# Two graph layers: the fourth chunk of q and k behind the third at a step's end, statistics and masks moved up, and the norm row sent as 16-byte pieces

### What does this kernel compute?

```
h = relu(layernorm(x))
alpha = softmax(relu((h Wq0)(h Wk0)^T) * (adj != 0), axis=1)
x = x + alpha (h W0)
h = relu(layernorm(x))
q, k, v = h Wq + bq, h Wk + bk, h Wv + bv        # 16 heads of 32
attn = softmax(where(adj == 0, -inf, q k^T / sqrt(32)), axis=-1)
x = x + (attn v) Wo + bo
```

### What does the change do?

The q and k of chunk 3 are computed directly behind those of chunk 2: in the prologue for pair 0, and at the end of each step for the next pair. ScalarE's copy of them with the bias moves along, and its `copy_t(n, 0)` goes behind the two `att_hi`. The waits on PSUM banks follow. On VectorE the layer-0 statistics of pair g+2 go from behind the masks to the beginning of the step, ahead of the first masked scores, and in the first step `normalise(g, 4)` goes behind `norm_apply`. The reciprocal deviation is written into the variance's place beside the mean, so that one transfer of 16-byte pieces (mean and reciprocal deviation of two graphs) replaces the two of 4-byte pieces. The row comes back in the order node, graph, which, and is read with a stride of 16 bytes, by one instruction for each graph where there was one for both. Its write now stands ahead of the adjacency's loads in the queue and its read ahead of the store.

```diff
-    norm_rows = nc.dram_tensor("norm_rows", [2, PAIR, P], F32)
+    norm_rows = nc.dram_tensor("norm_rows", [P, PAIR, 2], F32)
-        rstd = sb("rstd", [P, 2, PAIR])
-        norm_row = sb("norm_row", [P, 2, PAIR, P])
+        norm_row = sb("norm_row", [P, P, PAIR, 2])
+        def row_of(w, b):
+            return norm_row[:, :, b, w:w + 1].rearrange("p n w -> p w n").to_broadcast([P, C, P])
...
-                sp.dma_start(norm_rows[0].rearrange("b n -> n b"), mean_var[:, 0, :, 0],
-                             allow_slow_non_contiguous=True).then_inc(row_out, 16)
-                sp.dma_start(norm_rows[1].rearrange("b n -> n b"), rstd[:, 0],
-                             allow_slow_non_contiguous=True).then_inc(row_out, 16)
+                sp.dma_start(norm_rows[:], mean_var[:, 0]).then_inc(row_out, 16)
...
                     load_x(g + 2, parity)
                     load_xT(g + 2)
+                    write_norm(g + 2)
                     load_adj(g + 2)
-                    write_norm(g + 2)
+                    read_norm(g + 2)
                 if prev:
                     store(g - 1, 1 - parity)
-                if more2:
-                    read_norm(g + 2)
... GpSimd
-                pool.tensor_tensor(rstd[:, which], var_eps[:, which], minus_half[:],
+                pool.tensor_tensor(mean_var[:, which, :, 1], var_eps[:, which], minus_half[:],
...
-                pool.tensor_tensor(xT_sb[:].rearrange("p c b n -> p c (b n)"),
-                                   xT_sb[:].rearrange("p c b n -> p c (b n)"),
-                                   norm_row[:, 0:1].rearrange("p w b n -> p w (b n)").to_broadcast([P, C, PAIR * P]),
-                                   ALU.subtract).then_inc(xT_centred, 1)
+                for b in range(PAIR):
+                    last = pool.tensor_tensor(xT_sb[:, :, b], xT_sb[:, :, b], row_of(0, b), ALU.subtract)
+                last.then_inc(xT_centred, 1)
... ScalarE
             place_qk(0, 2)
+            place_qk(0, 3)
             def step(g, prev, more, more2):
-                if prev and more:
-                    copy_t(n, 0)
                 if prev:
                     att_hi(g - 1, 0)
                     att_hi(g - 1, 1)
+                if prev and more:
+                    copy_t(n, 0)
                 exp_scores(g, 0)
                 if prev and more:
                     copy_t(n, 1)
                 exp_scores(g, 1)
-                place_qk(g, 3)
                 exp_scores(g, 2)
...
                     place_qk(n, 2)
+                    place_qk(n, 3)
... VectorE
+                if prev and more2:
+                    norm0_stats(n + 1, parity)
                 mask_scores(g, parity, 0)
...
                     masks(n, 1 - parity)
-                if prev and more2:
-                    norm0_stats(n + 1, parity)
                 mask_scores(g, parity, 2)
...
                 if not prev:
-                    normalise(g, 4)
                     residual0(n, 1 - parity, 1)
...
                     norm_apply(1, n, xs[:, 1 - parity], xn1)
+                    normalise(g, 4)
                     normalise(g, 5)
... TensorE
-            for c in range(3):
+            for c in range(C):
...
                     project_t(n, 1)
-                if more:
-                    wait(pe, tT_ready, n, 2, 1)
-                project_q(g, 3)
-                project_k(g, 3)
                 if prev and more:
                     project_o(g - 1, 0)
                 elif prev:
                     project_last_step_o(g - 1, 0)
...
                     project_q(n, 2)
                     project_k(n, 2)
+                    project_q(n, 3)
+                    project_k(n, 3)
```

More of the change, by code:

```diff
@@ L294, in write_norm @@
                 sp.wait_ge(x_in, 16)
-                sp.dma_start(norm_rows[0].rearrange("b n -> n b"), mean_var[:, 0, :, 0],
-                             allow_slow_non_contiguous=True).then_inc(row_out, 16)
-                sp.dma_start(norm_rows[1].rearrange("b n -> n b"), rstd[:, 0],
-                             allow_slow_non_contiguous=True).then_inc(row_out, 16)
+                sp.dma_start(norm_rows[:], mean_var[:, 0]).then_inc(row_out, 16)
             def read_norm(n):
-                wait(sp, row_out, n, 32, -32)
+                wait(sp, row_out, n, 16, -16)
                 sp.wait_ge(x_in, 16)
-                sp.dma_start(norm_row[:].rearrange("p w b n -> p (w b n)"),
-                             norm_rows.rearrange("(a w) b n -> a (w b n)", a=1).to_broadcast([P, 2 * PAIR * P])
+                sp.dma_start(norm_row[:].rearrange("p n b w -> p (n b w)"),
+                             norm_rows.rearrange("(a n) b w -> a (n b w)", a=1).to_broadcast([P, 2 * PAIR * P])
                              ).then_inc(row_in, 16)
@@ L601, in norm_apply @@
                     nc.vector.tensor_scalar(xn[:, b], rows[:, b], mean_var[:, which, b, 0:1],
-                                            rstd[:, which, b:b + 1],
+                                            mean_var[:, which, b, 1:2],
                                             ALU.subtract, ALU.mult).then_inc([xn0_ready, xn1_ready][which], 1)
@@ L648, in scale_h0 @@
                 wait(dve, alpha_done, n, 1, 0)
[L649 to L652, removed]
+                for b in range(PAIR):
+                    last = nc.vector.scalar_tensor_tensor(hT0[:, :, b], xT_sb[:, :, b], 0.0, row_of(1, b),
+                                                          ALU.max, ALU.mult)
+                last.then_inc(hT0_ready, 1)
             def lo_h0(n):
@@ L988, in project_t @@
                 if k == 0:
-                    wait(pe, probsT_ready, n, UNITS, -UNITS)
+                    wait(pe, qk_ready, n, 4, 0)
                 else:
@@ L1043, in project_q @@
                     wait(pe, probsT_ready, g, UNITS, -1)
+                if c == 3:
+                    wait(pe, probsT_ready, g, UNITS, 0)
                 by_columns(banks[:, qk_bank[c], 0:PAIR * P], q_hi, q_lo, chunk(c), hT1_hi, hT1_lo, input_split)
@@ L1082, in transpose_probs @@
                 wait(pe, probs_ready, g, UNITS, u + 1)
-                if u == 0:
+                if u == 0 and more:
+                    wait(pe, tT_ready, g, 2, 3)
+                elif u == 0:
                     wait(pe, qk_ready, g, 4, 4)
```

### What did one profiled run look like?

How to read it: one execution, slowest core, us unless ns; L and a number is a source line. 1 busy time by engine, 2 the same in 40 slices (tenths; PEclk the granted TensorE clock), 3 DMA queues, 4 the chain that set the end, 5 groups by cost and what they waited for, 6 DMA issues and landing times.

```text
span 1501.2 us, 35585 instructions
## 1 busy us (share of the span) xinstructions
PE 1491.2 (99%) x13060; PEld 1333.6 (89%) x13060; DVE 1053.7 (70%) x2228; ACT 917.5 (61%) x3152; POOL 196.2 (13%) x133
## 2 busy tenths in 40 slices
PE   9999999999999999999999999999999999999999
PEld 6899888999888998889988899988899888999888
DVE  6966677766786666767667766677766677666775
ACT  4655575565665655756556656556565566565566
POOL 0111111011111111110111101111101111011100
PEclk9999999999999999999999999999999999999999
DMA  7102121111211121211112111121111221112100
GB/s 245 52 28 57 49 56 42 38 39 49 56 42 42 35 56 49 56 42 35 42 49 56 42 42 35 50 55 45 45 40 44 49 56 42 42 35 49 28 15 29
DMA packets 65510, 73.51 MB, mean 49 GB/s; under 512 B 21200, under 2 KB 37840, under 8 KB 65488
## 3 DMA queue, kind: packets, MB, share of 16 engines
q1 hardware_dynamic: 63760, 72.95, 17.8%
q10 hardware_dynamic: 1728, 0.27, 0.1%
HBM read 56.37 MB, written 16.84 MB: 49 GB/s over the span
## 4 chain that ended last, share of the span: by engine, by line
PE 93%; DVE 2%; DMA 2%; issue 2%; ACT 0%; POOL 0%; SPq 0%; another core or an unknown queue 0%; DVEq 0%; POOLq 0%; ACTq 0%
PE banks L920 34%; PE banks L931 12%; PE banks L932 11%; PE banks L933 11%; PE banks L1105 7%; PE banks L1077 4%; PE banks L1116 4%; PE banks L1004 4%; PE banks L943 2%; PE banks L1020 1%; PE banks L1021 1%; PE banks L1022 1%; DMA norm_rows<-rstd 1%; DMA probs<-in_L_gnn_wk 1%; DMA norm_row<-norm_rows 0%
## 5 line engine op out<-in xcount | busy, mean ns | idle before, releaser
L466 ACT ACTIVATE probs<-probs,nmax 128x128 f32<-128x128 f32 x1024 | 397.5, 397 | 61.2 <-DVE nmax L712 61.0
L707 DVE SCALAR_TENSOR_TENSOR probs<-banks,mask_add 128x512 f32<-128x512 f32 x256 | 169.7, 684 | 166.2 <-PE banks L1116 164.7
L466 ACT ACTIVATION_READ_ACCUMULATOR probs<-probs,nmax 128x1 f32 x1024 | 200.5, 196 | 0.7 <-issue 0.6
L719 DVE TENSOR_TENSOR probs<-probs,rsums 128x512 f32<-128x512 f32 x256 | 179.4, 701 | 8.7
L712 DVE TENSOR_REDUCE nmax<-probs 128x4 f32<-128x512 f32 x256 | 171.1, 678 | 1.2
L473 ACT ACTIVATE probs<-banks 128x512 f32<-128x512 f32 x256 | 144.6, 593 | 31.7 <-PE banks L1105 31.6
L931 PE MATMUL banks<-hT_hi,wq_hi 128*128 128x256 f32 x512 | 149.6, 292 | 0.0
L1105 PE MATMUL banks<-ident,probs 128*128 128x128 f32 x1024 | 146.0, 276 | 0.3 <-DVE probs L719 0.2
L932 PE MATMUL banks<-hT_lo,wq_hi 128*128 128x256 f32 x512 | 143.5, 280 | 0.0
L933 PE MATMUL banks<-hT_hi,wq_lo 128*128 128x256 f32 x512 | 143.4, 280 | 0.0
L933 PE MATMUL banks<-hT_hi,wk_lo 128*128 128x256 f32 x512 | 143.3, 280 | 0.0
(11 more groups left out here) (130 smaller groups left out, 3765.0 us busy)
## 6 DMA issues: line engine op xcount, KB each, us to landing
x_in_sb<-in_x SPq DMA_DIRECT2D x32, 512.0 KB, 3.3
out_x<-xs SPq DMA_DIRECT2D x31, 512.0 KB, 4.5
xT_sb<-in_xT SPq DMA_DIRECT2D x30, 512.0 KB, 3.3
norm_row<-norm_rows SPq DMA_DIRECT2D x30, 256.0 KB, 5.5
adj_sb<-in_adj SPq DMA_DIRECT2D x32, 128.0 KB, 2.1
adjT_sb<-in_adjT SPq DMA_DIRECT2D x32, 128.0 KB, 2.4
probs<-in_L_gnn_wq SPq DMA_DIRECT2D x4, 256.0 KB, 6.1
probs<-in_L_gnn_wk SPq DMA_DIRECT2D x4, 256.0 KB, 6.7
```

What stands on the lines that cost most here:

```text
L466: last = nc.scalar.activation(probs[:, u, j], probs[:, u, j], ACT.Exp, bias=nmax[:, u, j:j + 1], accum_out=sums[:, u, j:j + 1])
L707: nc.vector.scalar_tensor_tensor(probs[:, u], banks[:, 0:HC, i * P:(i + 1) * P], SCALE, mask_b, ALU.mult, ALU.add).then_inc(score_masked, 1)
L719: nc.vector.tensor_tensor(probs[:, u], probs[:, u], rsums[:, u].rearrange("p (h a) -> p h a", a=1).to_broadcast([P, HC, P]), ALU.mult).the ...
```

### What were the times without the change?

| | before |
|---|---|
| time, median of 3 | 1498.74 us |
| the profiled execution's own time | 1503.39 us |
| its span | 1501.2 us |
| TensorE busy | 1491.2 us, 99% |
| VectorE busy | 1053.7 us, 70% |
| ScalarE busy | 917.5 us, 61% |
| GpSimd busy | 196.2 us, 13% |
| mean granted TensorE clock | 0.999 |
| norm_row<-norm_rows, issue to landing | 5.5 us (median of 30) |

### What was expected?

The prediction took TensorE to bound the kernel, so a step costs its matmuls. Loop 0, last step plus 2.9, first step minus 1.0: 1498.7 + 2.9 - 1.0 = 1500.6 us, range 1497.0 to 1503.8.

### Did it help?

The kernel now needs 0.59% more time.

The changed kernel takes 1507.95 us (median of 4 runs, 1506.54 to 1508.53), the kernel before 1498.6 us (1498.33 to 1499.33). The ratio is 1.0059, interval 1.0048 to 1.0071: slower by 9.35 us. Measured again later, the same pair took 1508.42 and 1497.86 us.

The account below looks back on a forecast made before the run.

Parts of the forecast that it names:

- no clear change: Whole kernel: time within 0.2% of the kernel before, chance 0.54; slower by over 0.2% had 0.33, faster 0.13.
- the loop: Steady steps: no matmuls removed, slack freed where nothing waits; 0 us, or about 1 us less.
- The last step: Last step: q and k of chunk 3 no longer cover VectorE's chain, TensorE idles; plus 2.9 us.
- perhaps 1 us of clock: Last step: perhaps 1 us more if the clock falls; not in the sum.
- The first step: First step: idleness shrinks about 0.9 us, clock may hold, worth about 1.5 us; taken as minus 1 us.
- that collision: First step: with the earlier norm row, GpSimd's centring can meet the normalisation before the moved one; no separate size.
- The norm row: Loop: norm transfers start sooner, freeing slack where nothing waits; within the loop's 0 us.
- the late norm row: Loop: about 1 us less if a late norm row costs something now and then; not in the sum.

### Why was the prediction wrong?

Forecast were 1500.6 us, range 1497.0 to 1503.8, with no clear change the likeliest. Measured were 1507.95 us against 1498.6, 9.35 us slower, outside the range.

- **Main cause: addresses, 4.2 us or more, forecast at 0.** The step that failed: the loop was put at nothing, because the diff removes no matmuls and frees slack where nothing waits. The loop has no new wait, but its matmuls got slower. Dropping the 16-byte tensor `rstd` moved every SBUF tensor behind it, the hT inputs among them, 32 bytes down, and a step went from 45.86 to 46.00 us, 30 times over. With only the allocation of `rstd` moved behind all others, the kernel before went from 1500.91 to 1505.46 us, no instruction of the loop changed. With q and k of chunk 3 of the last pair put back into the last step the changed kernel took 1504.07 us, and with an unused tensor in the place of `rstd` as well 1499.33. And with 64 bytes there, and nothing else changed, it took 1488.62 us where the changed kernel took 1508.42 on the same chip. In the Trainium skill, the page "SBUF — State Buffer", section "Operand start alignment", asks that an operand start at a multiple of its element size. The section calls this a rule "about legality, not speed"; all these placements meet it, and the runs still lie 20 us apart.
- **The last step: the mechanism was right, the sum too small.** Forecast was that q and k of chunk 3, moved ahead of the last scores, would no longer cover VectorE's chain from those scores to the attention split, for 2.9 us and perhaps 1 us of clock, which the sum left out. TensorE idled 2.67 us there, and the output projection behind it took 4.43 us instead of 2.81, at a granted clock of 0.79. Together that costs about 4.0 us: between the starts of the last two products of probs and v lie 22.38 us, against 21.29 before with 2.93 us of q and k in it. With these matmuls put back in the last step, on top of the old addresses, the time fell from 1502.55 to 1499.33 us. In an execution with the same 2.66 us of idleness and no fall of the clock, the projection and its wait took 3.29 us. The term left out is thus the clock, 1.1 us, and it comes and goes: of the changed kernel's four timed executions three have a mean granted clock of 0.999, and the fourth, with 1.000, was the fastest, at 1506.54 us. In the two kernels with q and k back in the last step all 20 executions have 1.000. The Trainium skill, "TensorE: Matmul & The Clock Gate", section "What's actually happening", describes the gate's watch as free-running, not started by the kernel; four profiled executions with 2.66 to 2.67 us of idleness there, of which three had the fall and one had not, agree with it.
- **The first step: forecast as 1 us less.** From the first scores to the first pair's product of probs and v, in the second step, it was 38.3 us before (90.61 - 52.27) and 37.75 us after (93.46 - 55.71), 0.6 us less. But the profiled execution before had a granted clock of 0.84 in there; with the same order, `rstd` only allocated elsewhere, and a clock of 1.00 the stretch was 36.5 us (89.61 - 53.09). Against that one profile the changed kernel loses 1.2 us. The forecast was that 2.48 us of idleness would shrink by about 0.9; it did not shrink but moved, to 2.40 us in the same stretch. The first scores come 2.93 us later, and nothing covers VectorE's work on them: TensorE idles 0.78 us ahead of the first transpose of probs, where it had no wait before, so the cover that was lost in the last step was lost here too. It idles another 1.19 us ahead of the fourth unit's transposes. There the normalisation of the unit before the one that was moved took 1.54 us where others take 0.69: GpSimd's centring had started at 67.82 us, right ahead of it. The prediction named that collision, not the lost cover, and counted a gain. The Trainium skill, "GPSIMD Engine Reference", section "Key points", says that GpSimd shares its SBUF interfaces with VectorE and that instructions with two SBUF inputs contend; this normalisation has two, and the stretched duration agrees.
- **The norm row: right that it is off the path.** Scaling with the 16-byte stride takes VectorE 2.09 us in place of 1.22, the centring takes GpSimd 3.07 in place of 2.40, and the row lands in 3.3 us in place of 5.5. With the addresses and the last step as before and all of this in place, the kernel took 1499.33 us beside 1500.91. That takes in late steps too. In both profiles of the old order, the kernel before and the one with only the allocation of `rstd` moved, one step is about 2 us longer (47.94 and 47.75 us), and in none of the six profiles of the new order. It was not the late norm row that the prediction thought of: VectorE waited 3.07 us there while the DMA engines moved nothing. What held it is open, and so is whether the change removed it.

The sum from the traces is 4.2 (loop) + 4.0 (last step) + 1.2 (first step) = 9.4 us, against 9.35 measured. It compares with a run before without late steps and without the fall of the clock in the first step. The profiled execution had both, which is why the two spans differ by only 5.0 us: it took 1503.39 us, and less 3.0 us of longer steps and 1.8 us in the first step that is 1498.6, the median of the timed runs. The agreement to 0.1 us is closer than single profiles warrant. On the chip where the two causes were taken apart the kernel before took 1500.91 us, against 1498.6 in the first measurement and 1497.86 on the other chip, and the changed kernel comes to 1507.3 by the same sum (1504.07 + 1502.55 - 1499.33), only 6.4 us more. Most of what is missing to 9.35 us is the slower kernel before on that chip; why it is slower was not tested. What about the addresses sets the pace (the streamed tensor itself, its distance from the weights, or another tensor behind the pad) stays open too: all tensors behind the pad moved together.

### What carries over to other kernels?

In a loop that TensorE fills without a wait, compare the pace of matmuls that the change leaves alone; if they slow down, look at what the change did to the addresses of their tensors, and keep a pad in place of a dropped tensor before judging anything else. Then try other placements on purpose: 64 bytes were worth 19.8 us here, more than the rest of the change in either direction. Work moved ahead in the steady loop brought no wait there, but in the first and the last round it was the cover for another engine's chain, so look at those rounds on their own and leave them as they were where it was.

### What did the runs show of the hardware that was not expected?

- The pace of fp32r matmuls depends on where their tensors lie in SBUF. With `hT0_hi` at 154624, 154656 and 154688 a step took 46.00, 45.86 to 45.94, and 45.35 us (45.54 in one of four). The 48 matmuls of t took 5.79, 5.74 and 5.76 us, and the first 48 of q and k 5.79, 5.74 and 5.56 us, so not all products prefer the same place.
- The same idleness of 2.67 us at the same place was followed by a granted clock of 0.79 over 8 us in both profiles of the changed kernel and in the one with 64 bytes in the place of `rstd`, and by no fall in the one with the old addresses (2.66 us).
- VectorE scaled 2 x 512 columns in 2.09 us with the row read at a stride of 16 bytes, and 1024 in 1.22 us with a contiguous one. The split into two instructions is not enough to explain it: the masked scores, 512 columns without such a row, take 0.68 us, these 1.09 each. The Trainium skill, "SBUF — State Buffer", section "Door 1: The DMA port swizzle", speaks of 16-byte lines and a price for each access that goes to a new one, which fits.
- A small VectorE instruction seems to be held up behind GpSimd: `var_eps`, 0.17 us elsewhere, took 0.93 us in the loop, from 732.58 to 733.51 us, and ended with GpSimd's addition of the bias, from 731.09 to 733.48 us. That GpSimd held it up is read from these times alone. TensorE did not wait for it.
